# Scores of two chunks in a row in the expert units, and new tables of slots

### What does this kernel compute?

```python
h = _layernorm(x) * (1 + ca) + sa
x = x + ga * _L0_attn_ref(h, ...)          # 16 attention units
h = _layernorm(x) * (1 + cb) + sb
x = x + gb * _L0_ffn_ref(h, ...)           # 16 x 2 expert units

# attention, in both parts
scores = jnp.einsum('bhqd,bhkd->bhqk', q, k) / jnp.sqrt(HD)
probs = jax.nn.softmax(scores, axis=-1)
ctx = jnp.einsum('bhqk,bhkd->bhqd', probs, v)

# an expert's layer
x = _layernorm(x + o, n1w, n1b)
ff = jax.nn.relu(x @ l1w.T + l1b) @ l2w.T + l2b
return _layernorm(x + ff, n2w, n2b)
```

### What was edited?

Both tables of slots are new. In the expert units PE issues the scores of chunks c and c + 1 one after the other for even c, and then the other work that is due at c and at c + 1; the other engines still walk single chunks. In the attention units the order of issue is as before, apart from the slots. The body of `scores` is the code that stood in the loop.

```diff
--- before.py
+++ after.py
@@ -72,23 +72,24 @@
 
 
 SLOTS_A = {
-
-    "last quad": 1, "v": 2, "context back": 3, "max turn": 5, "context turn": 7, "h turn": 8,
-    "q, k": 11, "out": 12, "x turn": 12,
-
-    "x norm": 0, "context": 2, "max row": 6, "max lanes": 7, "context out": 9, "h out": 9,
-    "q out": 12, "k out": 13, "x out": 14,
-
-    "vx": 3, "norm": 3, "h sums": 4, "divide": 5, "h norm": 6, "x sums": 10, "residual": 13,
-    "sums": 14, "sums join": 14, "token sums": 15,
+    "v": 0, "last quad": 1, "context back": 2, "max turn": 5, "context turn": 7, "h turn": 8, "q, k": 11,
+    "out": 13, "x turn": 14,
+
+    "x norm": 0, "context": 1, "max row": 4, "max lanes": 7, "h out": 7, "context out": 11, "q out": 11,
+    "k out": 12, "x out": 14,
+
+    "vx": 1, "divide": 3, "h sums": 4, "h norm": 6, "norm": 7, "x sums": 12, "residual": 13, "sums": 15,
+    "sums join": 15, "token sums": 15,
 }
 SLOTS_F = {
-    "last quad": 1, "v": 2, "context back": 3, "x turn": 4, "max turn": 6, "context turn": 6, "hidden 0": 7,
-    "q, k": 8, "hidden 1": 10, "out": 10, "ffn 0": 15, "ffn 1": 15,
-    "context": 2, "x out": 5, "max row": 6, "max lanes": 7, "relu 0": 8, "q out": 9, "k out": 10,
-    "context out": 7, "relu 1": 13,
-    "last residual": 0, "last join": 3, "norm": 2, "vx": 3, "last norm": 6, "divide": 5,
-    "residual": 14, "sums join": 15,
+    "last quad": 1, "v": 2, "context back": 2, "x turn": 4, "max turn": 6, "hidden 0": 6, "context turn": 7,
+    "q, k": 10, "hidden 1": 10, "out": 15, "ffn 0": 15, "ffn 1": 15,
+
+    "context": 1, "x out": 4, "max row": 7, "context out": 7, "max lanes": 9, "relu 0": 9, "q out": 11,
+    "k out": 13, "relu 1": 13,
+
+    "last residual": 0, "norm": 3, "vx": 5, "divide": 5, "last join": 6, "last norm": 9, "residual": 15,
+    "sums join": 15,
 }
 
 
@@ -926,38 +927,48 @@
                                          start=(tier == 0 and t == 0), stop=(tier == TIERS - 1 and t == NT - 1))
                 last.then_inc(s_pv, 1)
 
+            def scores(f, c):
+
+                u, m = f.u, f.m
+                maxima = f.maxima if c >= LAG else f.maxrow
+                if f.scores:
+
+                    n = CH * u + c
+                    if c == 0:
+                        pe.wait_ge(s_mld, 32 * (u + 1))
+                    ge(pe, s_exp, n - 1)
+                if maxima:
+
+                    ahead, j = 2 if c >= LAG else 1, (c - LAG) % CH
+                    n = CH * (u + ahead) + j
+                    if c == LAG:
+                        pe.wait_ge(s_stack, 32 * (u + 3))
+                    ge(pe, s_red, n - 1)
+                    i = (m + ahead) % RING
+                for t in range(NT):
+                    if f.scores:
+                        r, rows_o = half(c)
+                        scored = te.matmul(ps_t[c % 2][:, t * S:(t + 1) * S], kst[m][rows_o, r, t * P:(t + 1) * P],
+                                           qst[m][rows_o, r], start=True, stop=True)
+                    if maxima:
+                        r, rows_o = half(j)
+                        last = te.matmul(ps_s[c % 2][:, t * S:(t + 1) * S], qst[i][rows_o, r, t * P:(t + 1) * P],
+                                         kst[i][rows_o, r], start=True, stop=True)
+                if f.scores:
+                    scored.then_inc(s_T, 1)
+                if maxima:
+                    last.then_inc(s_S, 1)
+
             def body(f):
                 u, m = f.u, f.m
                 p, w, z, q = u + 4, u - 1, u - 2, u + 1
+                paired = f.scores == 'f'
                 for c in range(CH):
-                    maxima = f.maxima if c >= LAG else f.maxrow
-                    if f.scores:
-
-                        n = CH * u + c
-                        if c == 0:
-                            pe.wait_ge(s_mld, 32 * (u + 1))
-                        ge(pe, s_exp, n - 1)
-                    if maxima:
-
-                        ahead, j = 2 if c >= LAG else 1, (c - LAG) % CH
-                        n = CH * (u + ahead) + j
-                        if c == LAG:
-                            pe.wait_ge(s_stack, 32 * (u + 3))
-                        ge(pe, s_red, n - 1)
-                        i = (m + ahead) % RING
-                    for t in range(NT):
-                        if f.scores:
-                            r, rows_o = half(c)
-                            scored = te.matmul(ps_t[c % 2][:, t * S:(t + 1) * S], kst[m][rows_o, r, t * P:(t + 1) * P],
-                                               qst[m][rows_o, r], start=True, stop=True)
-                        if maxima:
-                            r, rows_o = half(j)
-                            last = te.matmul(ps_s[c % 2][:, t * S:(t + 1) * S], qst[i][rows_o, r, t * P:(t + 1) * P],
-                                             kst[i][rows_o, r], start=True, stop=True)
-                    if f.scores:
-                        scored.then_inc(s_T, 1)
-                    if maxima:
-                        last.then_inc(s_S, 1)
+                    if not paired:
+                        scores(f, c)
+                    elif c % 2 == 0:
+                        scores(f, c)
+                        scores(f, c + 1)
                     if due(f.maxrow, "max turn", c):
                         pe.wait_ge(s_mparts, q + 1)
                         ge(pe, s_vx, f.nqk)
```

### Where does the old version spend its time?

The page is one execution under the profiler, slowest core; times in us unless marked ns, Lnnn a source line. Parts: engine busy times, 40 slices in busy tenths (PEclk is TensorE's granted clock), DMA queues, the critical chain, the costliest instruction groups (busy, mean ns, idle before and its releaser), DMA issues.

```text
span 945.6 us, 27219 instructions
## 1 busy us (share of the span) xinstructions
PE 790.8 (84%) x8012; PEld 424.7 (45%) x8012; DVE 718.8 (76%) x1794; ACT 637.0 (67%) x1350; POOL 554.2 (59%) x829
## 2 busy tenths in 40 slices
PE   1378788878687778799999999999999999999873
PEld 0223343434343334355555555555555555555542
DVE  3187999999878988688787787787787787788422
ACT  1216787777766767577777777777777777777750
POOL 4655667677643433357657657657657657655454
PEclk9999999999989999899999999999999999999995
DMA  6842433434234446456656656656656566563220
GB/s 194 313 141 79 138 101 116 122 109 126 80 102 140 126 127 182 133 163 196 184 165 191 180 171 187 178 170 190 176 180 185 172 181 189 166 180 110 69 72 6
DMA packets 189942, 141.55 MB, mean 150 GB/s; under 512 B 9508, under 2 KB 178596, under 8 KB 189876
## 3 DMA queue, kind: packets, MB, share of 16 engines
q1 hardware_dynamic: 187604, 139.43, 49.2%
q10 hardware_dynamic: 2272, 1.31, 0.5%
HBM read 99.50 MB, written 40.42 MB: 148 GB/s over the span
## 4 chain that ended last, share of the span: by engine, by line
PE 59%; issue 11%; DVE 11%; POOL 10%; ACT 5%; DMA 2%; POOLq 1%; ACTq 1%; SPq 0%; DVEq 0%
PE ps_c L924 15%; PE ps_t L951 15%; PE ps_f L1050 7%; PE ps_f L1044 7%; DVE nmax L823 5%; PE ps_m L1029 4%; PE ps_s L955 3%; PE ps_p L1005 2%; PE ps_p L995 2%; ACT csb L670 2%; ACT prob L650 2%; PE ps_f L988 1%; PE ps_p L1034 1%; POOL rem L545 1%; POOL parts L546 1%
## 5 line engine op out<-in xcount | busy, mean ns | idle before, releaser
L823 DVE TENSOR_REDUCE nmax<-ps_s 128x2 f32<-128x512 f32 x768 | 512.8, 684 | 135.7 <-PE ps_s L955 134.4
L650 ACT ACTIVATE prob<-ps_t 128x512 f32<-128x512 f32 x768 | 444.5, 601 | 191.6 <-PE ps_t L951 178.6
L951 PE MATMUL ps_t<-qst,kst 64*128 64x256 bf16 x1536 | 274.6, 276 | 61.5 <-DVE nmax L823 46.2
L955 PE MATMUL ps_s<-kst,qst 64*128 64x256 bf16 x1536 | 281.3, 281 | 8.6 <-DVE nmax L823 5.1
L924 PE MATMUL ps_c<-prob,vx 128*32 128x256 f32 x3072 | 209.1, 390 | 0.0
L951 PEld LDWEIGHTS ps_t<-qst,kst 64*128 64x128 bf16 x1536 | 96.6, 94 | 239.2 <-DVE nmax L823 105.3
L924 PEld LDWEIGHTS ps_c<-prob,vx 128*32 128x32 f32 x3072 | 81.9, 110 | 71.2 <-issue 25.2
L545 POOL TENSOR_TENSOR rem<-qk,parts 128x512 f32<-128x512 f32 x48 | 55.5, 1157 | 97.7 <-ACT parts L707 97.7
L955 PEld LDWEIGHTS ps_s<-kst,qst 64*128 64x128 bf16 x1536 | 96.2, 95 | 23.3 <-DVE nmax L823 14.9
L1044 PE MATMUL ps_f<-y1T,wp 128*128 128x256 f32 x256 | 71.0, 401 | 1.6 <-ACT hid L684 0.9
L1050 PE MATMUL ps_f<-wp,hid 128*128 128x128 f32 x512 | 67.4, 286 | 2.0 <-ACT hid L684 1.9
(11 more groups left out here) (129 smaller groups left out, 1122.0 us busy)
## 6 DMA issues: line engine op xcount, KB each, us to landing
qst<-qk_s SPq DMA_DIRECT2D x48, 512.0 KB, 4.1
kst<-qk_s SPq DMA_DIRECT2D x48, 512.0 KB, 5.1
wp<-wp_d SPq DMA_DIRECT2D x32, 579.0 KB, 4.1
qk_s<-parts SPq DMA_DIRECT2D x96, 192.0 KB, 2.0
qk_s<-parts SPq DMA_DIRECT2D x96, 128.0 KB, 2.0
rows<-row_d SPq DMA_DIRECT2D x32, 384.0 KB, 4.7
wq<-wq_d SPq DMA_DIRECT2D x32, 193.0 KB, 2.9
mod<-mod_s SPq DMA_DIRECT2D x16, 384.0 KB, 7.3
```

The source lines that it names most:

```text
L650: a.activation(prob[:, c % 8], ps_t[c % 2][:], ACT.Exp, scale=SCALE).then_inc(s_exp, 1)
L823: ve.tensor_reduce(nmax[:, (m if c >= LAG else m + 1) % 2, :, j], ps_s[c % 2][:].rearrange("p (t k) -> p t k", t=NT), AX.X, ALU.max, negat ...
L951: scored = te.matmul(ps_t[c % 2][:, t * S:(t + 1) * S], kst[m][rows_o, r, t * P:(t + 1) * P], qst[m][rows_o, r], start=True, stop=True)
L955: last = te.matmul(ps_s[c % 2][:, t * S:(t + 1) * S], qst[i][rows_o, r, t * P:(t + 1) * P], kst[i][rows_o, r], start=True, stop=True)
```

### What were the times without the change?

| what | us |
|---|---|
| median of 3 runs | 948.56 (948.01 to 950.02) |
| the profiled execution | 947.45 |
| its span | 945.6 |
| PE busy | 790.8 (84%) |
| DVE busy | 718.8 (76%) |
| ACT busy | 637.0 (67%) |
| POOL busy | 554.2 (59%) |
| mean granted clock of PE | 0.981 of full speed |

### What happened to the run time?

Run time went down by 2.2%.

| | before | after |
|---|---|---|
| median, us | 948.66 (948.01 to 950.02, 4 runs) | 927.70 (925.80 to 928.85, 4 runs) |
| ratio | | 0.9775, 95% interval 0.9756 to 0.9795 |
| span of the profiled execution, us | 945.6 | 926.1 |
| PE busy, us | 790.8 | 780.1 |
| DVE busy, us | 718.8 | 715.9 |

What follows compares the result with a forecast made beforehand. PE was taken to bound the expert units and DVE the attention units. From 948.6 us, -17 us (0.54 us less over 32 expert units) and -1 us for attention gave 930.6; predicted 931 us, range 917 to 947.

Steps and rivals of the forecast that it cites:

- What bounds the expert units: Expert units: PE sets the pace, busy 95.4 of 100 us in a 17.64 us unit, partly with turns between kinds of work.
- The price of a turn: PE, expert units: each merge saves 0.12 us on scores, about as much on other work; 4 merges, roughly 1.0 us a unit.
- The waits: Expert units: two buffers per kind of scores make a pair's second chunk wait for DVE and ACT, about 1.1 us a unit.
- The steady unit and the sum: Expert units: period near 17.0 us, allowed 17.1, so -17 us over 32 units; with -1 us for attention, 930.6 us.
- The attention units: Attention part: DVE bounds it, busy 92.5 of 100 us, and its work is unchanged; -1 us, a few us either way.
- The other side: Expert units: second scores hold up PE's other work, a unit takes 17.8 us, about 954 us in all; chance of slower 0.15.

### Why was the prediction right?

**Main cause.** The kernel became faster because PE, which set the pace of the expert units, turns 8 instead of 12 times a unit from scores to other work and back. With the pairs alone, on the old slots, the kernel took 935.3 us, where the kernel before took 949.1 beside it, and the steady expert unit 17.05 instead of 17.64 us. With the new slots alone it took 977.9 us. Both together took 927.7, and the steady unit 17.20 us.

**What bounds the expert units.** The prediction named PE, busy 95.4 of 100 us, and said that part of this busy time is the price of turns. That held: PE's work per unit, its time without waits, fell from about 16.65 to 15.69 us, with the same 174 matmuls. With the new slots and single chunks, which turn 10 times a unit, it was 16.3 us. The page "Perfetto Trace Analysis" of the Trainium skill (section "Identifying the Most-Contended Engine") says that the busy share of matmuls is no good measure of how near TensorE is to its limit. The trace agrees: at 95% it still had 0.96 us a unit to give.

**The price of a turn.** The prediction read 0.12 us saved for the scores each time two chunks' scores are issued in a row, and guessed as much for the other work that then stands together: 4 such merges, 1.0 us, and PE's work at 15.8 us. Measured: 0.48 us for the scores and 0.48 us for the other work, 0.96 in all. With the pairs alone the other work gave 0.28, so part of the second 0.48 comes from how the new slots group it. The page "TensorE: Matmul & The Clock Gate" of the Trainium skill (section "Step-by-step: what each phase is for") says that in a stream the drain of one matmul overlaps the fill of the next. The trace agrees inside a block of scores, where matmuls of 0.27 to 0.28 us start 0.11 to 0.12 us apart. A lone chunk of scores holds PE for 0.33 us and a second one right behind it adds 0.21; why a turn costs the other 0.12 us is not shown by any run.

**The waits.** The prediction gave 1.1 us of waits a unit, from two buffers and DVE's uneven load. Measured: 1.5 us. This is the term that was mis-sized. With the pairs on the old slots the waits were 1.2 us, so the two buffers and their readers do account for about what was forecast; the missing part lies with POOL, which the prediction left out. Its list of DVE's busy slots (0, 2 to 5, 14 and 15) is also that of the old table, without the last norm at 6. The new table moved two results that POOL works on: DVE's last join (the statistics that POOL's sequence starts from) from slot 3 to 6 and its last norm from 6 to 9. POOL stood idle 85.2 us in 24 units for that join (61.1 in 23 before), ran late, and let DVE wait for the residual that POOL adds, 18.6 us in 12 of 24 units. With only POOL's residual moved ahead of the rest of its sequence the kernel took 920.9 us; with only those two slots of DVE back it took 913.9 us, the waits were 0.9 us a unit, and a unit 16.58 us. So these two slots cost some 14 us of the gain.

**The steady unit and the sum.** The prediction gave 17.1 us for a unit and -17 us for 32 units. The steady unit measured 17.20, and 22 of them gave 10.5 us. That 17.1 came so near is in part luck: PE's work and the waits of the forecast make 15.8 + 1.1 = 16.9 us, and the 0.2 us added on top had no source; it covered half of the wait that was missing. The sum came out near the forecast by luck as well, since the first six expert units gave 6.0 us, more than their share of 3.2. That is a piece the prediction had not seen. With the pairs alone these units took 107.9 us as before, with the new slots alone 110.7, and with the pairs, the experts' new table and the old attention table 99.8, so it takes the experts' table and the pairs together. In the second of these units PE waits 1.96 us at one place for DVE with the pairs on the old slots, and 1.12 us at that place with the experts' new table. Which slot does it was not isolated.

**The attention units.** The prediction allowed -1 us, since DVE's work there is unchanged. The row that runs once per unit stretches over 255.1 instead of 256.8 us in that part. Kernels with the same attention table differ there by about 2 us (255.1 to 257.1 with the new one, 256.8 to 258.9 with the old one). With the old attention table in the changed kernel the time was 2.3 us higher, with overlapping intervals. So the attention table has an effect of 2 us or less, and none is shown clear of noise.

**The other side.** The prediction feared that the second scores of a pair hold up all of PE's other work, up to a unit of 17.8 us and 954 us in all. Such waits do exist: in the steady units of the changed kernel 2 or 3 of 8 pairs last over 0.65 instead of 0.54 us, with the pairs on the old slots 3 or 4 of 8. But with the pairs alone all waits together grew by only 0.2 us a unit, against 0.76 us saved.

### What carries over to other kernels?

An engine that looks 95% busy can have time to give in the turns between kinds of work. Measure one piece alone and two in a row, from start to start, and count the turns. A static table of slots fits one order of issue only; tables that were worth 8 us with the pairs cost 29 us without them. When the busiest engine gets faster, ask of each engine with slack when its sequence starts, not only how busy it is: POOL was busy two thirds of the time, and still two results of DVE that POOL works on, each three slots later, cost 14 us.

### What was unexpected of the hardware?

In the kernel with the pairs on the old slots a stretch of lower clock stands behind one wait in the first expert units. PE stood still for 1.96 us (up to 366.80), worked again for about 1.6 us at full clock, with another wait of 0.34 us in it, and then ran slower. The busy time by stretch: the stretch and its length, the busy time of PE, PEld, DVE, ACT and POOL, the granted clock, the share of DMA, and GB/s.

```profile
367.00:368.00 1.00, 0.66 (x12) 0.29 (x12) 1.00 (x3) 0.66 (x2) 0.79 (x2) 1.00 0.43 122
368.00:369.00 1.00, 1.00 (x16) 0.27 (x10) 0.91 (x2) 0.54 (x1) 0.00 (x0) 0.72 0.66 90
369.00:370.00 1.00, 1.00 (x12) 0.44 (x8) 0.13 (x1) 0.17 (x1) 0.00 (x0) 0.50 0.98 273
...
371.00:372.00 1.00, 1.00 (x6) 0.83 (x5) 1.00 (x4) 0.41 (x1) 0.40 (x1) 0.57 0.96 329
372.00:373.00 1.00, 1.00 (x18) 0.59 (x20) 1.00 (x3) 0.53 (x2) 0.73 (x1) 1.00 0.96 344
```

The granted clock is 1.00, then 0.72, 0.50 and 0.57, then 1.00 again: PE was at the lower of its two levels (1.2 instead of 2.4 GHz) from about 368.4 to 371.9 us, although it was busy all that time. A matmul of the scores took 0.42 us there instead of 0.27. The unit around it took 18.8 us, beside 16.9 in the kernel before, where PE waited 1.60 us at the same place (up to 363.75) and the granted clock stayed at 1.00. So part of what the pairs alone did not gain in the first expert units stands in this stretch. That the wait brought the lower clock is not shown: no run changes the wait alone. From 420 to 820 us the granted clock was 1.00 before and after, so the clock has no part in the gain there.
